# Four graph layers in one kernel: new orders of the engines' work, weight folds at other places, constant products added

**Profiler page.** The page is one execution under the profiler, slowest core; times in us unless marked ns, Lnnn a source line. Parts: engine busy times, 40 slices in busy tenths (PEclk is TensorE's granted clock), DMA queues, the critical chain, the costliest instruction groups (busy, mean ns, idle before and its releaser), DMA issues.

```text
span 985.7 us, 20377 instructions
## 1 busy us (share of the span) xinstructions
PE 932.9 (95%) x6904; PEld 888.6 (90%) x6904; DVE 788.2 (80%) x2967; ACT 688.0 (70%) x1415; POOL 676.6 (69%) x713
## 2 busy tenths in 40 slices
PE   6678999999999999999999999999999999999973
PEld 5568999999999999999999999999999999999862
DVE  3656788888888888888888888888888888888753
ACT  2256678777777777777777777777777777777631
POOL 1245787777777877777778777777787777777641
PEclk9799999999999999999999999999999999999995
DMA  8111121222232112222222212223212123111100
GB/s 250 34 49 60 60 49 48 51 71 70 66 70 69 51 46 53 71 71 65 71 69 51 61 38 71 67 69 71 71 49 66 33 71 90 36 49 38 29 11 22
DMA packets 72408, 59.95 MB, mean 61 GB/s; under 512 B 15600, under 2 KB 71920, under 8 KB 72304
## 3 DMA queue, kind: packets, MB, share of 16 engines
q1 hardware_dynamic: 72304, 58.65, 22.1%
HBM read 50.21 MB, written 8.42 MB: 59 GB/s over the span
## 4 chain that ended last, share of the span: by engine, by line
PE 91%; DVE 4%; ACT 2%; POOL 1%; issue 1%; DMA 0%; SPq 0%; ACTq 0%; POOLq 0%; DVEq 0%
PE ps L1032 45%; PE ps L1039 23%; PE ps L1021 14%; PE ps L1130 3%; PE ps L1123 1%; PE ps L1118 1%; PE ps L1045 1%; PE ps L1217 1%; POOL RL L345 1%; PE ps L1157 1%; DMA cols<-in_bkey 0%; ACT X L452 0%; DVE sm L748 0%; DVE wk_lo L714 0%; DVE Y L763 0%
## 5 line engine op out<-in xcount | busy, mean ns | idle before, releaser
L349 POOL TENSOR_TENSOR sm<-sm,minus_half 128x2 f32<-128x2 f32 x128 | 100.5, 785 | 113.6 <-DVE sm L759 112.1
L1032 PE MATMUL ps<-Y,RB 128*128 128x258 f32 x768 | 111.3, 288 | 7.9 <-DVE Y L763 4.6
L452 ACT ACTIVATE X<-Z,sm 128x256 f32<-128x256 f32 x192 | 104.7, 597 | 17.0 <-DVE Z L965 10.5
L1032 PEld LDWEIGHTS ps<-Y,RB 128*128 128x128 f32 x768 | 98.8, 191 | 9.1 <-DVE Y L763 5.2
L748 DVE BATCH_NORM_STATS2 sm<-Z 128x6 f32<-128x256 f32 x256 | 95.8, 416 | 2.3
L345 POOL TENSOR_TENSOR RB<-E,RB 128x512 fp32r<-128x512 f32 x64 | 83.0, 1297 | 6.4 <-ACT RB L447 6.1
L1021 PE MATMUL ps<-wk_hi,RA 128*128 128x512 f32 x256 | 85.6, 396 | 0.2 <-DVE Y L763 0.2
L345 POOL TENSOR_TENSOR RL<-R,RH 128x1024 fp32r<-128x1024 f32 x32 | 76.7, 2396 | 3.0 <-ACT RH L447 3.0
L447 ACT ACTIVATE Y<-ps 128x512 fp32r<-128x512 f32 x96 | 57.5, 599 | 26.2 <-DVE K L858 24.5
L1032 PE MATMUL ps<-RA,RB 128*128 128x256 f32 x512 | 71.6, 282 | 4.3 <-ACT RB L480 3.1
L345 POOL TENSOR_TENSOR RB<-U,RB 128x512 fp32r<-128x512 f32 x32 | 41.6, 1299 | 48.9 <-ACT RB L447 48.9
(11 more groups left out here) (193 smaller groups left out, 3233.7 us busy)
## 6 DMA issues: line engine op xcount, KB each, us to landing
A<-in_adjT SPq DMA_DIRECT2D x96, 256.0 KB, 3.3
xT<-in_xT SPq DMA_DIRECT2D x32, 256.0 KB, 2.7
x<-in_x SPq DMA_DIRECT2D x32, 256.0 KB, 3.0
out_x<-O SPq DMA_DIRECT2D x32, 256.0 KB, 2.2
w_bc<-deg_rows SPq DMA_DIRECT2D x32, 128.0 KB, 4.4
st_w<-in_W2T SPq DMA_DIRECT2D x1, 512.0 KB, 5.9
st_w<-in_W1T SPq DMA_DIRECT2D x1, 512.0 KB, 5.9
deg_rows<-sm SPq DMA_DIRECT2D x32, 1.0 KB, 7.8
```

The lines of the kernel that those rows point to most:

```text
L349: pool.tensor_tensor(rstd(l, g), veps(l, g), minus_half[:, :], ALU.pow).then_inc(s["rs" + l], 1)
L452: last = act.activation(dst[:, t, :], src[:, t, :], ACT.Identity, bias=nbias(l, g)[:, t:t + 1], scale=rstd(l, g)[:, t:t + 1])
L1032: pe.matmul(out, lhs(i, k, a), rhs(i, k, b), start=(i % per_bank == 0 and k == 0 and m == 0), stop=False)
```

**Starting point.**

| what | value |
|---|---|
| median of 3 runs | 987.65 us (987.07 to 987.73) |
| the profiled execution: its own time | 987.52 us |
| the profiled execution: span of the trace | 985.7 us |
| TensorE (PE) busy | 932.9 us, 95% |
| VectorE (DVE) busy | 788.2 us, 80% |
| ScalarE (ACT) busy | 688.0 us, 70% |
| GpSimd (POOL) busy | 676.6 us, 69% |
| chain that ended last, share of PE | 91% |

**Reference program.**

```python
# layer 0, attention weighted by the adjacency
weight = adj * exp((x @ Wq.T + bq) @ (x @ Wk.T + bk).T)
x = layernorm(x + (weight / rowsum(weight)) @ (x @ Wv.T + bv))
# layer 1, graph attention with two hops of the transition matrix
Xw = x @ Wv1 + bv1;  sj = Xw @ aw[:d];  si = Xw @ aw[d:]
T = adj * exp(leaky_relu(sj[None, :] + si[:, None] + ab, 0.2));  T = T / rowsum(T)
x = layernorm(x + relu(x @ Wk[0] + T @ x @ Wk[1] + T @ T @ x @ Wk[2] + sum(bk)))
# layer 2, hypergraph convolution twice; H = (adj != 0)
h = layer_norm(relu(conv(x, W1) + b1)) * gamma + beta
x = layernorm(x + conv(h, W2) + b2 + x)
# layer 3, mean over the neighbours
x = layernorm(x + relu(concat(x, (adj @ x) / rowsum(adj)) @ W.T))
```

**Change tried.** The lists of the load queue, GpSimd, ScalarE and VectorE have new orders and, for some operations, another lag. TensorE's list is the same but for `ss`, which comes after the next turn's `v`. `Wkey`, `Wq` and `bq` are loaded first; `bq` lies behind `Wq`, so that one product gives the score weight and the key column, and the product with `bkey` comes after graph 0's `v`. The folds and splits of layers 2 and 3 move from turn 0 to turn 1, but for `layer2_operands` and the high parts on ScalarE, which stay in turn 0 or 1. `busy` multiplies constants of no use to the result (128 x 256, fp32r): 52, 39, 27 and 5 times in turns 0 to 3, and 44, 57 and 10 times in turns 33 to 35, the last; 12 products of ones stand at the start.

```diff
--- before.py
+++ after.py
@@ -213,7 +213,9 @@
-        st_wq, st_wk = R2[:, 0:2, :], R2[:, 2:4, :]
+        st_wk = E1[:, :, :]
+        st_wqb = R2[:, :, :].rearrange("p t n -> p (t n)")[:, 0:DT * DY].rearrange("p (k n) -> p k n", n=DY)
+        st_wq, bq_col = st_wqb[:, :, 0:D], st_wqb[:, :, D]
         gam_w2 = R2
@@ -224,11 +226,12 @@
-        mm_qk, mm_c = bank(3, 0), ps[3][:, 1, 0:DT]
+        mm_qkc = ps[3][:, :, 0:D + 1]
+        mm_qk, mm_c = mm_qkc[:, :, 0:D], mm_qkc[:, :, D]
         mm_s = ps[2][:, 1, 0:2 * DT].rearrange("p (t c) -> p t c", t=DT)
...
         mm_w2b, mm_w2_sum = bank(2, 0)[:, 1], bank(3, 1)[:, 1]
-        bq_col, bk_col = cols[:, 0:2], cols[:, 2:4]
+        bk_col = cols[:, 2:4]
         awj_col, awi_col = cols[:, 4:6], cols[:, 6:8]
@@ -256,10 +259,10 @@
+            weights(ld_score, (st_wk, tiles(A["Wkey"])), (st_wq, tiles(A["Wq"])), (bq_col, column(A["bq"], DT)))
+            weights(ld_qk, (bk_col, column(A["bkey"], DT)))
             load("xT", xT, ld_xT, 0)
-            weights(ld_score, (st_wk, tiles(A["Wkey"])), (bq_col, column(A["bq"], DT)), (bk_col, column(A["bkey"], DT)))
             weights(ld_value, (st_vT, tiles(A["WvT"])))
-            weights(ld_qk, (st_wq, tiles(A["Wq"])))
             weights(ld_bv, (bv_bc[:, :], A["bv"].partition_broadcast(P)))
@@ -318,15 +321,15 @@
-            for k in range(B + 7):
+            for k in range(B + 6):
                 reload(k, load_xT, 0)
-                reload(k, load_A1, 3)
-                reload(k, load_A0, 2)
-                reload(k, load_x, 1)
-                turn(k, store, 7)
-                reload(k, load_A3, 4)
-                turn(k, degree_row, 3)
-                turn(k, degree_spread, 3)
+                reload(k, load_A3, 3)
+                reload(k, load_x, 0)
+                reload(k, load_A0, 0)
+                reload(k, load_A1, 1)
+                turn(k, store, 6)
+                turn(k, degree_spread, 2)
+                turn(k, degree_row, 1)
             for q in range(2):
@@ -422,24 +425,24 @@
                 run(xT_lo, 0)
-                run(rs4, 5)
-                run(aT_lo, 4)
-                run(w1_lo, 2)
-                run(rs0, 1)
-                run(r_lo, 3)
                 run(rs1, 2)
...
                 run(xb, 0)
+                run(T, 1)
                 run(u_lo, 2)
-                run(T, 1)
                 run(rs3, 3)
...
                 run(pT_lo, 0)
-
-            walk(B, tick, 6)
+                run(aT_lo, 3)
+                run(w1_lo, 1)
+                run(rs0, 0)
+                run(r_lo, 2)
+                run(rs4, 4)
+
+            walk(B, tick, 5)
@@ -610,40 +613,42 @@
                 run(x3T_hi, 4)
+                run(r, 3)
                 run(HTb_step, 1)
-                run(r, 3)
                 run(w1_hi_step, 2)
...
                 run(r_hi, 3)
+                run(ya_sb, 4)
                 run(G_hi_step, 1)
-                run(outp, 5)
                 run(x1, 1)
...
                     layer3_high()
+                run(yb_hi, 4)
                 run(x1T_hi, 1)
-                run(ya_sb, 4)
-                run(yb_hi, 4)
                 run(x2, 2)
+                if k == 0:
+                    act.wait_ge(p_done, 2)
+                run(v_hi_step, 0)
                 run(x2_hi, 2)
+                run(zs, 1)
+                run(yf_hi, 3)
+                run(y2_hi, 1)
                 if k == 0:
                     act.wait_ge(p_done, 4)
-                run(v_hi_step, 0)
-                run(yf_hi, 3)
-                run(zs, 1)
-                run(y2_hi, 1)
                 run(t_hi, 0)
+                run(e1, 1)
+                run(u_hi, 2)
+                run(aT_hi, 3)
+                run(outp, 5)
+                run(eT, 0)
                 if k == 0:
                     layer1_high()
-                run(u_hi, 2)
-                run(e1, 1)
-                run(aT_hi, 3)
-                run(eT, 0)
-                if k == 0:
-                    layer2_high()
                 run(T_hi, 1)
...
                 run(pT_hi, 0)
+                if k == 0:
+                    layer2_high()
@@ -668,19 +673,18 @@
                 dve.memset(half[:, :, D + 1:DY].bitcast(F32), 0.0)
-            dve.wait_ge(ld_score, 16 * 3)
+            dve.wait_ge(ld_qk, 16)
             dve.wait_ge(p_const, 1)
             repeat(rep_bk, bk_col, DT).then_inc(p_rep, 1)
+            dve.wait_ge(ld_value, 16)
+            split(v_hi[:, :, 0:D], v_lo[:, :, 0:D], st_vT)
             dve.wait_ge(p_mm, 1)
             step(dve.tensor_copy(v_hi[:, :, D], mm_c))
-            dve.tensor_tensor(v_lo[:, :, D], mm_c, v_hi[:, :, D].bitcast(F32), ALU.subtract)
-            dve.wait_ge(ld_value, 16)
-            split(v_hi[:, :, 0:D], v_lo[:, :, 0:D], st_vT).then_inc(p_done, 1)
+            dve.tensor_tensor(v_lo[:, :, D], mm_c, v_hi[:, :, D].bitcast(F32), ALU.subtract).then_inc(p_done, 1)
+            step(dve.tensor_copy(qk_hi[:, :, :], mm_qk))
             dve.wait_ge(p_mm, 2)
-            dve.tensor_copy(qk_col[:, :], mm_qk_col).then_inc(p_done, 1)
-            split(qk_hi[:, :, :], qk_lo[:, :, :], mm_qk).then_inc(p_done, 1)
-            dve.wait_ge(p_mm, 3)
             dve.tensor_copy(bqbk[:, :], mm_bqbk).then_inc(p_done, 1)
+            dve.tensor_tensor(qk_lo[:, :, :], mm_qk, qk_hi[:, :, :].bitcast(F32), ALU.subtract).then_inc(p_done, 1)
             for lo_zero in [Y[:, 1, :, D:DY] for Y in (Y0, Y1, Y3)] + [w2_lo[:, :, D:DY]]:
@@ -689,6 +693,8 @@
                 dve.memset(hi_zero.bitcast(F32), 0.0)
+            dve.wait_ge(p_mm, 3)
+            dve.tensor_copy(qk_col[:, :], mm_qk_col).then_inc(p_done, 1)
             dve.wait_ge(p_done, 4)
@@ -973,13 +979,18 @@
                 run(lk, 1)
+                run(y2_lo, 1)
                 run(u, 2)
-                run(y2_lo, 1)
                 run(t_lo, 0)
...
                     layer1_weights()
+                if k == 1:
+                    layer2_folded()
+                    layer2_split()
+                    layer2_weights()
+                    layer3_weights()
                 run(z3, 3)
@@ -990,24 +1001,19 @@
                     layer1_folded()
-                if k == 0:
-                    layer2_operands()
                 run(z0, 0)
...
                 if k == 0:
-                    layer2_folded()
-                    layer2_split()
-                    layer2_weights()
-                    layer3_weights()
+                    layer2_operands()
                 run(sqs, 2)
                 run(h1, 1)
+                run(G_lo_step, 0)
                 run(dinv, 0)
-                run(G_lo_step, 0)
                 run(stats1, 1)
-                run(x2b, 2)
                 run(x1T_lo, 0)
+                run(yb_lo, 3)
                 run(hstat, 2)
-                run(yb_lo, 3)
+                run(x2b, 1)
                 run(scol, 0)
@@ -1046,18 +1052,22 @@
+            pe.wait_ge(p_const, 1)
+            for _ in range(12):
+                pe.matmul(ps[3][:, 1, 0:P], ones[:, :], ones[:, :], start=True, stop=True)
+
             pe.wait_ge(ld_score, 16 * 3)
             for d in range(DT):
-                last = plain(mm_c[:, d:d + 1], lambda k: st_wk[:, k, tl(d)], lambda k: bq_col[:, k:k + 1], DT)
-            last.then_inc(p_mm, 1)
-            pe.wait_ge(ld_qk, 16)
-            for d in range(DT):
-                plain(mm_qk[:, d], lambda k: st_wk[:, k, tl(d)], lambda k: st_wq[:, k, :], DT)
-            for d in range(DT):
-                last = plain(mm_qk_col[:, d:d + 1], lambda k: st_wq[:, k, tl(d)], lambda k: bk_col[:, k:k + 1], DT)
+                last = plain(mm_qkc[:, d, :], lambda k: st_wk[:, k, tl(d)], lambda k: st_wqb[:, k, 0:D + 1], DT)
             last.then_inc(p_mm, 1)
...
             plain(mm_bqbk, lambda k: rep_bk[:, k, :], lambda k: bq_col[:, k:k + 1], DT).then_inc(p_mm, 1)
+
+            def fold_query():
+                pe.wait_ge(ld_qk, 16)
+                for d in range(DT):
+                    last = plain(mm_qk_col[:, d:d + 1], lambda k: st_wq[:, k, tl(d)], lambda k: bk_col[:, k:k + 1], DT)
+                last.then_inc(p_mm, 1)
@@ -1071,6 +1081,10 @@
                 plain(mm_w2_sum, lambda k: ones[:, :], lambda k: gam_w2[:, k, :], HT_).then_inc(p_mm, 1)
+
+            def busy(out, count):
+                for _ in range(count):
+                    pe.matmul(out, v_hi[:, 0, 0:P], v_hi[:, 0, 0:D], start=True, stop=True)
@@ -1253,36 +1267,85 @@
                 run(v, 0)
+                if k == 0:
+                    fold_query()
+                run(ss, 3)
                 if k == 1:
...
                 run(y2, 1)
+                if k == 35:
+                    busy(bank(0, 1)[:, 0], 10)
                 run(ag, 4)
+                if k == 1:
+                    busy(bank(3, 0)[:, 0], 3)
+                if k == 2:
+                    busy(bank(3, 0)[:, 0], 9)
+                if k == 3:
+                    busy(bank(3, 0)[:, 0], 3)
```

(44 more changed lines are left out.)

**After the run.** The edit hardly moved the run time (+0.32%).

| | before | after |
|---|---|---|
| median of 7 runs each | 987.07 us (985.31 to 988.58) | 989.88 us (988.96 to 993.96) |
| the profiled execution: its own time, span | 987.52, 985.7 us | 993.96, 992.1 us |
| TensorE busy | 932.9 us, 95% | 961.8 us, 97% |

The ratio is 1.0032, with a 95% interval of 1.0016 to 1.0048: the change made the kernel slower by about 3 us. The profiled execution of after is the longest of its seven, by 4 us over the median, so its absolute times are read with care.

What follows compares the result with a forecast made beforehand. The prediction took TensorE to bound the kernel, with gains only at its start and end: 4 + 8.5 - 3 + 4 = 13.5 us less, giving 974 us, between 966 and 983 (faster 0.9, same 0.03, slower 0.07).

Steps and rivals of the forecast that it cites:

- 10.5 were forecast: Start of the kernel: 4 us from less folding, 8.5 us at graph 0, 1 us of clock, less 3 us for collisions.
- 3 were forecast: End of the kernel, 960 to 980 us: TensorE work at full clock takes 3 us less.
- A gain has to come from the first 95 us and the last 55 us: Whole kernel: TensorE is busy 30 us of 30 in the middle, so only its waits at both ends can shrink.
- The strongest way to the other side: Full stretch: new engine and load orders leave TensorE waiting 0.6 us in about 28 graphs, adding 17 us, 991 us; slower 0.07.
- 4 us from fewer folds: Start: twelve of 28 folding records stay before graph 0's values, most others leave the chain; 4 us less.
- 8.5 us at graph 1's values: Graph 0: layer 2 and 3 weights move to the next turn, VectorE's low half follows at once; about 8.5 us less.
- the 12.5 us forecast: Start: the 4 us from less weight folding and the 8.5 us from graph 0, before the collision charge and the clock.
- The 5.47 us that the forecast took for the folds of layers 1 and 2: Graph 0: TensorE's time on these folds, which would no longer stand before the Gram product; part of the 8.5 us term.
- I charge 3 us for what collides: Next turn: the moved 6 us of VectorE work meets a turn whose TensorE also has waits; costs 3 us.
- The clock, 4 us: Head and end: added products fit in waits and keep the clock up; 1 us less in the head, 3 at the end.

**Why the prediction was wrong.**

The forecast was 974 us, some 13 us faster; the kernel became about 3 us slower (989.88 us, ratio 1.0032). The main cause of the loss is a place that the forecast priced at nothing, the steady stretch: VectorE's `x2b` (twice the layer 2 input plus a bias), moved there to just ahead of `scol` and `yf`, runs beside GpSimd's first small operation of the layer 2 norm, which then takes 0.58 us instead of 0.20. `yf`, the normalised values, waits for GpSimd, TensorE's `uT`, the next product into their bank, waits for `yf`, and each of the about 28 steady turns lasts 28.35 us instead of 28.11, together about 6.7 us. The 0.38 us could cost 0.24 because the new list also puts the moments that GpSimd waits for later in the turn, behind another operation: of 0.73 us that GpSimd had to spare before, 0.15 were left. This is read from the traces; no run put the moments back alone. With `x2b` alone put back, the turn was 28.13 us and the kernel took 983.29 us, 0.9974 of before: the sign of the whole change hangs on this one line. With TensorE's sum of squares, `ss`, alone put back the turn stayed at 28.35 us. With `x2b` put behind `yf`, still at its new lag, the small operation was back at 0.20 us and the wait was gone, so the overlap and not the lag made it long; the kernel took 987.79 us, since `x2b` at that place ran beside another GpSimd operation and TensorE's score product `sT` became 0.17 us longer in each turn.

`x2b` decides the sign, but it is not the larger part of the miss. With it alone put back the kernel gained 0.26%, not the 1.4% forecast. In the trace of that run the start gave 4.8 us by graph 1, where 10.5 were forecast (4, 8.5 and 1 of the clock, less 3); two stalls and a turn that is 0.02 us longer cost 3.6 us in between; and the end gave 4.0 us, where 3 were forecast.

The Trainium skill's page "SBUF — State Buffer" says under "Who interferes with whom" that a VectorE instruction with two SBUF inputs contends with a GpSimd instruction that reads SBUF, and that the order of issue decides which of the two is blocked. `x2b` reads two tiles in SBUF, and the trace agrees in the main: the GpSimd operation began 0.16 us after `x2b` and ended 0.06 us after it.

Point by point:

- "A gain has to come from the first 95 us and the last 55 us": it was right that a gain could not come from the middle. The step that failed is the other half: the change was taken to cost nothing there, because TensorE showed 30 us busy of 30; it cost 0.24 us in each turn. It shows the same after, with a turn that is 0.24 us longer; the busy share hides waits of that size, since the records of products overlap: `uT`'s first started 0.24 us before the end of `siT`'s record before, and 0.01 us before it after.
- "The strongest way to the other side": a wait of 0.6 us in each of 28 graphs was named, with a time of 991 us. That is the kind of thing that happened, at 0.24 us; the engine lists were the place. That its 991 us lies near the measured time is luck, as it left the whole gain at the start standing. It got a chance of 0.07, too little for a change that gave three engines new orders around a TensorE that has no slack.
- The two terms at the start, 4 us from fewer folds and 8.5 us at graph 1's values: graph 0's values came 4.2 us earlier (9.66 us after 13.90), though the folding ended 6.2 us earlier and a wait of 1.97 us on TensorE, which the forecast did not have, took a part of that back; and graph 1's 8.5 us earlier in the profiled execution of after, which had a clock of 0.58 and 0.74 there. In the run with `x2b` and the load list put back, VectorE's low half of the Gram matrix came 11.2 us earlier than before, near the 12.5 us forecast. The 5.47 us that the forecast took for the folds of layers 1 and 2 are layer 2's alone; layer 1's stood apart from them, at 22.61 us.
- "I charge 3 us for what collides": this step failed by size. In that same run VectorE's `w1` of graph 0, the step behind its first hop, was only 4.0 us earlier than before: 7 us of the 11 were given back in turn 1, where 3.46 us of the fold on TensorE and some 9 us of splits on VectorE stand on the chain ahead of graph 0's first hop. The splits had been taken as the 6 us that they took before; in turn 1 they run beside GpSimd, and the three low parts among them took 6.7 us on the chain instead of 3.6. With the same work back in turn 0, where GpSimd stands idle, they were short again (1.23 us for the first, 2.19 with the change). Not all was given back: with these weights put back in turn 0 the kernel took 993.97 us, 0.5% more than with the change, so the move gains about 5 us, in part perhaps by a fuller clock. That the giving back is the moved work's doing is read from the chain; no run gave it another place in turn 1.
- The clock, 4 us: the term held, and may have been too small. Without the products of constants the kernel took 995.35 us, 1.0100 of before, so they are worth about 6.7 us in the kernel as changed, between 4 and 9 by the intervals. At the end the kernel gained 4.2 us (60.1 us behind the last graph's `w1` before, 55.9 after), and 3.1 of it went when the products were left out (59.0 us).
- Not foreseen at all: two stalls of 1.6 and 1.3 us in the trace of the change, at the same graphs in each kernel with the new load list and absent before. With the old load list and `x2b` put back, both were gone and the time was 981.63 us (0.9956), but that is not told apart from the 983.29 us with `x2b` alone by the runs' intervals, and two smaller delays took their place. ScalarE's `t_hi` began 2.1 and 1.8 us after the start of TensorE's last product of `t` in the two stalls, 0.32 us in nearly all other graphs; loads hung at both, but also at two places without a stall. Why TensorE's signal came late there stays open.

In the profiled execution the parts add up: nothing left of the gain in the head (0.0 at graph 1, in part since the clock was low there in this execution), 10.6 us lost in between, of it 6.7 to 7 by `x2b`, about 3 in two stalls and less than 1 us left over, and 4.2 us gained at the end, 6.4 us in all. In the median run, 4 us shorter, the loss is about 3 us.

**What to carry to other kernels.**

Where the bounding engine is full, read the length of a turn, from one start of an instruction to its next, and not the busy share; a new order of the other engines' lists is worth checking for overlaps that lengthen a short operation on a tight chain. A block of work moved out of one stage is worth what it frees there less what it holds up in the next: look for the first operation in line behind it at the new place, and for what runs beside it there (6.1 us of VectorE work became 9.1). And a gain (here 4.8 us by graph 1 and 4.0 us at the end, in the trace with `x2b` put back) can hide behind one line that costs a quarter of a microsecond per turn.

**What the runs showed of the hardware.**

- A GpSimd operation on 128x2 elements took 0.57 to 0.58 us instead of 0.19 to 0.20 while VectorE ran a two-input operation of 0.68 us on 128x512, and a power 1.07 us instead of 0.69; in the other direction that VectorE operation took 0.87 us beside a GpSimd operation that had begun first.
- VectorE's subtractions that read two tiles in SBUF took 2.19 to 2.29 us (128x1024) and 1.75 us (128x512) beside GpSimd's operations, 1.22 to 1.23 and 0.68 to 0.69 us with GpSimd idle; two subtractions on GpSimd took 4.45 us together there, 1.3 us each elsewhere.
- Five loads of 256 KB issued in 2.5 us moved at 21 to 31 GB/s for some microseconds at certain turns, and then at 287 to 297 GB/s (traces of the change and of `x2b` put back). In two of these turns TensorE's signal to ScalarE came some 1.5 us late, in one of them that to VectorE too; at 440 and 666 us loads hung as well and no signal was late. That one caused the other is not shown.
- About 230 products of no use to the result made the kernel about 6.7 us shorter (4 to 9 by the intervals) and kept the granted clock up through waits: between 970 and 980 us it was 1.00 with them and 0.66 without.
